# First half's statistics and turns moved into the end of attention, with filler matmuls in TensorE's pauses: a two-layer transformer kernel on Trainium2

## The chip, the cores and the metric

The kernel runs on one core of one Trainium2 chip. The metric is the device time of one execution in microseconds (us), as the median of several runs. One execution was also recorded by the hardware profiler, and all rows below are from it.

## What is computed

Two layers on x of 2 x 512 tokens with 256 channels. Each layer normalises x, computes an attention and a mixture of experts from the same normalised tokens, and adds both to x:

```python
xn = _layernorm(x, axis=-1)
x = x + _L0_attn_ref(xn, ...) + _L0_ffn_ref(xn, ...)   # causal softmax attention, 16 heads on 4 kv heads; 16 experts, top 4, hidden 448
xn = _layernorm(x, axis=-1)
x = x + _L1_attn_ref(xn, ...) + _L1_ffn_ref(xn, ...)   # linear attention, elu + 1; 8 experts, top 2, hidden 128, and a shared expert
```

This document is about the seam between them: the last head group of layer 0's attention, its output projection, the sum, and the layer norm `(x - mean) / sqrt(var + 1e-5)` from which layer 1's queries, keys and values are made.

## The kernel before

The kernel is written in one block per engine (`sync`, `gpsimd`, `scalar`, `vector`, `tensor`), and each engine runs its instructions in the order in which they are written; semaphores tie them together. The 1024 tokens are 8 tiles of 128, four in each batch half (`TPS` is 4). `acc` holds x and the sums, `xn` normalised tiles (and, at the end of layer 0, the attention's output per token), `xT` tiles turned so that channels are on partitions. `ps` is PSUM with 8 banks.

The order of layer 0 comes from one list, `mixed_steps`, which PE, ACT and DVE all walk through; each takes the kinds of items that concern it. Attention has 8 groups (4 kv heads of 2 halves). In each group there are 16 `prob` items (scores turned, then the exponential on ACT, written to `pT`), after every fourth a `causal` item (DVE masks the diagonal block), then `value` (PE), and at the end `out` (PE turns `oT`, DVE divides by the row sums into `xn`, `o_norm`). The expert tiles of layer 0 are woven among them. Behind the last expert tile 32 slots are left: slots 0 to 15 hold group 7's `prob` items with `causal` items in slots 4, 8 and 12; slot 16 holds its last `causal`, slot 17 its last `value` and slot 22 its `out`. Beside slot 2 stands `turn_first` (PE turns the first half's attention output in `turn_output(0)`, DVE copies it to `xT`) and beside slot 8 `project_first` (`project_output(0)`: 8 matmuls with `wo0`, two passes each in the trace, into banks 6 and 7).

After the list, PE runs `turn_output(1)` and `project_output(1)` for the second half, then `transpose_x(1, 0)`, which turns the first half's newly normalised tiles (banks 6 and 7, which must have been added first: `wo_add`), and then layer 1's queries and keys (`query_block`, `key_block`). ACT copies the second half's turned output (L766), takes the root `sqrt_var(1)` (L631, with a table load ahead, as exponential and root are in different tables), and copies the turned `xT` (L635). DVE runs, for the first half, `add_and_measure(0)` and `(1)` (L827 adds two tiles of projected output to `acc`, L833 takes statistics), then `root(1)`: aggregation (L843), the variance plus epsilon (L845, `var_ready`), the wait for ACT's root (`std_ready`), its reciprocal with one Newton step (L848 to L852); then `scale` (L856) writes `xn` tile by tile, and `evacuate_xT` (L861) copies half of `xT`. The same follows for the second half.

The sums that L827 adds to are in DRAM: POOL scatters every expert tile onto `m0y` (L617), and SP loads it back into `acc` in four pieces once the last has landed (L452, semaphores `back`).

The order of the list around its end:

```python
    left = rest[taken:]
    beside = {2: [("turn_first",)], 8: [("project_first",)]}
    for n, slot in enumerate(left):
        items += beside.get(n, []) + slot
```

Of the kernel before, what the change touches and what calls it, by code (L numbers as in the profile page):

```python
# [33 lines left out]
P = 128  # L34
# [43 lines left out]
def mixed_steps(m, groups, tps):  # L78

    rest = []
    for step in range(-2, groups + 1):
        for i in range(16):
            slot = []
            if 0 <= step < groups:
                slot.append(("prob", step, i))
            if step + 2 < groups:
                slot.append(("score", step + 2, i))
            if 0 <= step < groups and i % 4 == 0 and i:  # L100
                slot.append(("causal", step, i // 4 - 1))
            if step >= 1 and i == 0:
                slot.append(("causal", step - 1, tps - 1))
            if 0 <= step < groups and i % 4 == 2 and i > 4:
                slot.append(("value", step, i // 4 - 1))
            if step >= 1:
                if i == 1:
                    slot.append(("value", step - 1, tps - 1))
                if i == 6:
                    slot.append(("out", step - 1))  # L110
            if i == 4 and 0 <= step + 1 < groups:
                slot.append(("send", step + 1))
            if i == 9 and 0 <= step + 1 < groups:
                slot.append(("fetch", step + 1))
            if i == 1 and 0 <= step + 1 < groups:
                slot.append(("neg", step + 1))
            rest.append(slot)
    items = [("rows", 0)]
    along = (1, 1, 1, 0)
    taken = 0  # L120
    for t in range(m.tiles + 1):
        for n, piece in enumerate((([("gate", t)] if t < m.tiles else []) + ([("rows", t + 1)] if t + 1 < m.tiles else []),
                                   [("up", t), ("hidden", t)] if t < m.tiles else [],
                                   [("down", t - 1)] if t else [],
                                   [("turn", t)] if t < m.tiles else [])):
            items += piece
            for slot in rest[taken:taken + along[n]]:
                items += slot
            taken += along[n]
    left = rest[taken:]  # L130

    beside = {2: [("turn_first",)], 8: [("project_first",)]}
    for n, slot in enumerate(left):
        items += beside.get(n, []) + slot
    return items
# [9 lines left out]
def build(nc, a, out):  # L145
# [4 lines left out]
    TPS = S // P  # L150
# [17 lines left out]
    with ExitStack() as ctx:  # L168
# [459 lines left out]
        def _(act):  # L628
# [91 lines left out]
            for kind, *which in steps0:  # L720
# [9 lines left out]
                elif kind == "turn":  # L730
                    t, = which
                    act.wait_ge(m.h_ps, t + 1)
                    at_least(act, m.y_ps, t)
                    nc.scalar.copy(hT[0:m.HP, t % 2], ps[0:m.HP, 7, :].rearrange("p (b n) -> p b n", n=P)).then_inc(m.hT_sb, 1)  # L734
                elif kind == "send":

                    g, = which
                    act.wait_ge(nmax_ready, 2 * (g + 1))
                    act.dma_start(nmax_dram[g].rearrange("w i n -> i w n"), nmax[:, :, g % 2, :].bitcast(F32)).then_inc(nmax_out, 16)
                elif kind == "fetch":  # L740

                    g, = which
                    b, kv = divmod(g, KV)
                    act.wait_ge(nmax_out, 16 * (g + 1))
                    act.dma_start(qa[96:100, 2 * kv:2 * kv + 2, b * S:(b + 1) * S].bitcast(F32),
                                  nmax_dram[g].rearrange("w (s pair t) n -> (w s) pair (t n)", s=2, pair=2)).then_inc(nmax_in, 16)
                elif kind == "prob":
                    g, i = which
                    kb, j = divmod(i, GRP)
                    n = g * 16 + i  # L750
                    act.wait_ge(st_ps, n + 1)
                    at_least(act, pv_used, g * TPS + kb - 1)
                    if n == 0:
                        for some, count in zip(q_in, Q_IN):
                            act.wait_ge(some, count)
                    nc.scalar.activation(pT[:, kb % 2, j, kb * P:S], ps[:, 1 + n % 2, kb * P:S], ACT.Exp).then_inc(p_sb, 1)  # L756
                elif kind == "value" and which[1] == TPS - 1:
                    g = which[0]
                    act.wait_ge(pv_used, TPS * (g + 1))
                    if g >= 2:  # L760
                        act.wait_ge(s_ps, unit_of["out", g - 2] + 1)
                    nc.scalar.copy(oT[:, g % 2, :], ps[:, 3, :]).then_inc(o_sb, 1)

            for c in range(CC):
                act.wait_ge(ot_ps, CC + c + 1)
                nc.scalar.copy(xT[:, c, S:2 * S], ps[:, 4 + c, :]).then_inc(ot_sb, 1)  # L766
            sqrt_var(1, slice(0, TPS))
            evacuate_xT(1, 0)
            sqrt_var(2, slice(TPS, NT))
            def exp_min(n, src):  # L770
# [43 lines left out]
        def _(dve):  # L814
# [22 lines left out]
                add_attention(i)  # L837
                statistics(slice(2 * i, 2 * i + 2))

            def root(n, tiles):  # L840

                for t in range(tiles.start, tiles.stop):
                    last = nc.vector.bn_aggr(mv[:, t, :], bn[:, t, :])  # L843
                link(last)
                nc.vector.tensor_scalar(rstd[:, 0, tiles], mv[:, tiles, 1], EPS_LN, None, ALU.add).then_inc(var_ready, 1)  # L845
                dve.wait_ge(std_ready, n + 1)

                link(nc.vector.reciprocal(rstd[:, 2, tiles], rstd[:, 1, tiles]))  # L848
# [1 line left out]
                link(nc.vector.tensor_tensor(rstd[:, 3, tiles], rstd[:, 3, tiles], rstd[:, 0, tiles], ALU.mult))  # L850
                link(nc.vector.tensor_scalar(rstd[:, 3, tiles], rstd[:, 3, tiles], -0.5, 1.5, ALU.mult, ALU.add))
                link(nc.vector.tensor_tensor(rstd[:, 2, tiles], rstd[:, 2, tiles], rstd[:, 3, tiles], ALU.mult))  # L852

            def scale(tiles):
                for t in range(tiles.start, tiles.stop):
# [189 lines left out]
            for kind, *which in steps0:  # L1045
# [53 lines left out]
                elif kind == "turn_first":  # L1099
                    for c in range(CC):  # L1100
                        dve.wait_ge(ot_ps, c + 1)
                        nc.vector.tensor_copy(xT[:, c, 0:S], ps[:, 4 + c, :]).then_inc(ot_sb, 1)

            add_and_measure(0)
            add_and_measure(1)
            root(1, slice(0, TPS))
            scale(slice(0, TPS))
            evacuate_xT(1, 0)
            add_and_measure(2)
# [94 lines left out]
        def _(pe):  # L1204
# [26 lines left out]
            def turn_output(b):  # L1231

                for c in range(CC):
                    for t in range(TPS):
                        last = nc.tensor.transpose(ps[:, 4 + c, t * P:(t + 1) * P], xn[:, b * TPS + t, c * P:(c + 1) * P], ident[:])
                    last.then_inc(ot_ps, 1)

            def project_output(b):
                pe.wait_ge(ot_sb, CC * (b + 1))
# [150 lines left out]
            for kind, *which in steps0:  # L1390
# [107 lines left out]
                elif kind == "project_first":  # L1498
                    pe.wait_ge(w_in1, 64)
                    pe.wait_ge(m0.hT_sb, m0.tiles)  # L1500
                    pe.wait_ge(m0.y_sb, m0.tiles)
                    project_output(0)

            pe.wait_ge(o_norm, G)
            pe.wait_ge(o_sb, G)
            pe.wait_ge(ot_sb, CC)
            turn_output(1)
            project_output(1)

            def shared_expert(b, part):  # L1510
# [15 lines left out]
                    last = mm_(ps[:, K1_BANKS[t], :], xT[:, c, t * P:(t + 1) * P], wkv1[:, c, :], start=c == 0, stop=c == CC - 1)  # L1526
                last.then_inc(k1_ps, 1)

            pe.wait_ge(wo_add, 2)
            transpose_x(1, 0)  # L1530
            pe.wait_ge(xT_act, 3)
            pe.wait_ge(xT_dve, 3)
            query_block(0)
# [128 lines left out]
```

## Time and profile before

| | us |
|---|---|
| median of 3 runs | 522.13 (522.03, 522.13, 523.77) |
| the profiled execution's own time | 523.88 |
| its span on the core | 522.1 |
| TensorE matmul busy in it | 465.7 (89%) |
| VectorE busy | 277.1 (53%) |
| ScalarE busy | 182.8 (35%) |
| GpSimd busy | 221.4 (42%) |

The mean granted clock of TensorE was 0.958 of full speed. In the views PE is TensorE's matmuls, PEld its weight loads, DVE VectorE, ACT ScalarE, POOL GpSimd, SP SyncE. A matmul on 32-bit floats is recorded as two instructions, so the eight of a projection stand as x16. Times in the views are from the span's start; what ended an engine's idle time stands in brackets behind a row.

### The profile page before, as it was taken

The page shows a single profiled execution, that of the slowest core. Times are in us where ns is not written, and L with a number is a line of the kernel's source. Part 1 is how long each engine was busy: PE and PEld are TensorE (multiplying, and loading weights), DVE is VectorE, ACT ScalarE, POOL GpSimd, SP SyncE. Part 2 cuts the span into 40 slices and gives each one's busy share as a digit, 9 for nine tenths or more (in the row PEclk, how much of TensorE's full clock was granted, in tenths as well). Part 3 has the DMA queues.
Part 4 walks back from the last instruction along what each step waited for, and adds up shares of the span by engine and source line. Part 5 has one row for each costly group of instructions (what it writes and reads, how often), then busy time and mean ns, then how long its engine had stood idle before and what let it go on. Part 6 is the DMA issues. An engine that isn't in the chain of part 4 may idle for free.

```text
span 522.1 us, 7956 instructions
## 1 busy us (share of the span) xinstructions
PE 465.7 (89%) x2275; PEld 309.3 (59%) x2275; DVE 277.1 (53%) x893; ACT 182.8 (35%) x423; POOL 221.4 (42%) x210
## 2 busy tenths in 40 slices
PE   2990899999999999999999999999996999999950
PEld 2350476666666666666666666666654546788830
DVE  8695254545545545545445555444335658735535
ACT  3650122223334334334334334334343453124420
POOL 5003365565455455455454455444210001776550
PEclk9995799999999999999999999999996999999985
DMA  8789987355552444452534422212154130333227
GB/s 230 255 194 152 227 252 210 73 148 146 148 148 41 131 97 110 129 146 43 138 81 110 135 42 37 40 20 25 20 142 151 36 127 7 105 101 93 82 80 241
DMA packets 33047, 61.27 MB, mean 117 GB/s; under 512 B 7632, under 2 KB 22352, under 8 KB 32944
## 3 DMA queue, kind: packets, MB, share of 16 engines
q1 hardware_dynamic: 19792, 42.12, 27.1%
q0 software_dynamic: 12736, 18.39, 18.1%
q8 instruction: 22, 0.36, 0.3%
q10 hardware_dynamic: 480, 0.26, 0.2%
q14 instruction: 17, 0.14, 0.1%
HBM read 42.38 MB, written 14.17 MB: 108 GB/s over the span
## 4 chain that ended last, share of the span: by engine, by line
PE 83%; DVE 10%; DMA 3%; issue 1%; ACT 1%; POOL 0%; SPq 0%; POOLq 0%; DVEq 0%
PE ps L1411 27%; PE ps L1431 16%; PE ps L1422 4%; PE ps L1483 4%; PE ps L1291 4%; PE ps L1450 4%; PE ps L1471 3%; PE ps L1526 3%; DMA xg<-m0x,m0ids 2%; PE ps L1398 2%; PE ps L1305 2%; PE ps L1242 2%; PE ps L1220 1%; PE ps L1520 1%; DVE work L966 1%
## 5 line engine op out<-in xcount | busy, mean ns | idle before, releaser
L1411 PE MATMUL ps<-m0wug,xgT 128*128 x376 | 160.0, 548 | 0.7 <-ACT xgT L648 0.7
L617 POOL DMA_INDIRECT m0y<-vf,m0dest x47 | 78.9, 1678 | 121.6 <-DVE vf L1063 104.2
L1070 DVE CUSTOM_DVE_ANT_0 xT<-ps,mask_qk 128x128 f32<-128x128 f32 (+3 forms) x128 | 62.1, 485 | 87.9 <-PE ps L1450 87.9
L756 ACT ACTIVATE pT<-ps 128x512 f32<-128x512 f32 (+3 forms) x128 | 56.1, 442 | 123.9 <-PE ps L1471 123.8
L1431 PE MATMUL ps<-m0wd,hT 112*128 x376 | 90.1, 382 | 0.0
L1411 PEld LDWEIGHTS ps<-m0wug,xgT 128*128 128x128 f32 x376 | 66.1, 192 | 40.0 <-issue 39.3
L1431 PEld LDWEIGHTS ps<-m0wd,hT 112*128 112x128 f32 x376 | 68.9, 190 | 13.5 <-issue 5.1
L585 POOL DMA_INDIRECT xg<-m0x,m0ids x47 | 46.2, 984 | 67.6 <-DVE m0ids L975 33.3
L590 POOL DMA_INDIRECT m0w_row<-m0w,m0w_at x47 | 44.9, 956 | 15.6 <-issue 13.1
L585 POOL DMA_INDIRECT later<-m1x,m1ids x23 | 21.9, 950 | 65.6 <-DVE m1ids L975 58.9
L1063 DVE TENSOR_SCALAR vf<-ps,m0w_row 128x256 f32<-128x256 f32 x47 | 22.7, 484 | 44.3 <-PE ps L1431 44.3
L734 ACT COPY hT<-ps 112x512 f32<-112x512 f32 x47 | 27.5, 585 | 51.1 <-PE ps L1422 50.5
L1056 DVE SCALAR_TENSOR_TENSOR work<-work,ps 128x448 f32<-128x448 f32 x47 | 29.2, 621 | 24.8 <-DVE work L1051 13.6
L729 ACT ACTIVATE work<-ps 128x448 f32<-128x448 f32 x47 | 25.6, 544 | 45.3 <-PE ps L1411 45.3
L648 ACT COPY xgT<-ps 128x256 f32<-128x256 f32 x70 | 25.8, 369 | 28.6 <-PE ps L1398 14.4
L1398 PEld LDWEIGHTS ps<-ident,xg 128*128 128x128 f32 x94 | 13.4, 144 | 32.4 <-issue 19.9
L1471 PE MATMUL ps<-qa,ka 128*128 128x512 f32 (+3 forms) x64 | 31.8, 496 | 0.9 <-ACT pT L756 0.8
L1471 PE MATMUL ps<-qa,kup 128*128 128x512 f32 (+3 forms) x64 | 31.8, 497 | 0.5 <-ACT pT L756 0.4
L1051 DVE SCALAR_TENSOR_TENSOR work<-work,ps 128x448 f32<-128x448 f32 x47 | 28.9, 614 | 5.0 <-ACT work L729 5.0
L1398 PE MATMUL ps<-ident,xg 128*128 128x128 f32 x94 | 18.5, 279 | 12.4 <-DMA xg<-m0x,m0ids 12.4
L1422 PE MATMUL ps<-ident,work 128*112 128x128 f32 x188 | 28.5, 274 | 0.0
L620 POOL DMA_INDIRECT m1y<-vf,m1dest x23 | 22.1, 961 | 14.1 <-DVE vf L1005 13.2
(248 smaller groups left out, 641.4 us busy)
## 6 DMA issues: line engine op xcount, KB each, us to landing
m0wug<-in_wug SPq DMA_DIRECT2D x16, 896.0 KB
m0wd<-in_wd SPq DMA_DIRECT2D x16, 448.0 KB
qa<-q_parts SPq DMA_DIRECT2D x24, 128.0 KB, 13.2
m0wug<-in_wug SPq DMA_DIRECT2D x1, 2048.0 KB, 10.9
pT<-m1y SPq DMA_DIRECT2D x8, 256.0 KB, 4.9
acc<-in_x SPq DMA_DIRECT2D x2, 512.0 KB, 4.1
qa<-kup SPq DMA_DIRECT2D x2, 512.0 KB, 6.6
m0x<-xn SPq DMA_DIRECT2D x1, 1024.0 KB, 8.5
```

Source lines behind the costliest of these rows:

```text
L585: pool.indirect_dma_start(out=target, out_offset=None, in_=m.x_dram, in_offset=bass.IndirectOffsetOnAxis(ap=m.ids[:, n:n + 1], axis=0)).th ...
L590: pool.indirect_dma_start(out=m.w_row[:, n:n + 1], out_offset=None, in_=m.w_dram, in_offset=bass.IndirectOffsetOnAxis(ap=m.w_at[:, n:n + 1 ...
L617: pool.indirect_dma_start(out=m.y_dram, out_offset=to, in_=ysb[:, n % YBUF, :], in_offset=None, compute_op=ALU.add).then_inc(m.y_out[0], 16)
L756: nc.scalar.activation(pT[:, kb % 2, j, kb * P:S], ps[:, 1 + n % 2, kb * P:S], ACT.Exp).then_inc(p_sb, 1)
L1051: nc.vector.scalar_tensor_tensor(out=ga[:, t % 2, :], in0=th[:, t % 2, :], scalar=1.0, in1=ps[:, 4, 0:m.H], op0=ALU.add, op1=ALU.mult).the ...
L1056: nc.vector.scalar_tensor_tensor(out=hh[:, t % 2, :], in0=ga[:, t % 2, :], scalar=0.5, in1=ps[:, 5, 0:m.H], op0=ALU.mult, op1=ALU.mult).th ...
L1070: nc.vector.tensor_tensor_reduce(xT[:, 0, 0:L], ps[:, 0, 0:L], mask_qk[:, S - L:S], 1.0, NEG, ALU.add, ALU.max, rowmax[:, g, i:i + 1]).the ...
L1398: last = nc.tensor.transpose(ps[:, 6, c * P:(c + 1) * P], xg[:, t % XBUF, c * P:(c + 1) * P], ident[:])
L1411: last = mm_(ps[:, bank, 0:m.H], xgT[:, t % 2, c, :], m.wug[:, bass.ds(slot, 1), c, part, :].rearrange("p a n -> p (a n)"), start=c == 0, ...
L1422: last = nc.tensor.transpose(ps[0:m.HP, 7, b * P:(b + 1) * P], hh[:, t % 2, b * m.HP:(b + 1) * m.HP], ident[:])
L1431: last = mm_(ps[:, 6, 0:D], hT[0:m.HP, t % 2, b, :], m.wd[:, bass.ds(slot_d, 1), b, :].rearrange("p a n -> p (a n)"), start=b == 0, stop=b ...
L1471: mm_(ps[:, 1 + n % 2, kt * P:S], keys[:, kv, k0:k0 + P], qa[:, h // 2, k0:(b + 1) * S], start=True, stop=True).then_inc(st_ps, 1)
```

## The change

Three things, all at the end of layer 0.

- `root` is split into `variance` (aggregation, epsilon, `var_ready`) and `invert` (the wait for `std_ready` and five small steps). Two new items stand in the list: `measure_first` beside slot 9 (DVE: both adds and statistics of the first half, and `variance`), and `root_first` beside slot 17 (ACT: `sqrt_var(1)`; DVE: `invert`). The code behind the list loses them.
- On PE, `transpose_x(1, 0)` moves from behind `project_output(1)` to ahead of it.
- `keep_running(n)` multiplies the constant ones matrix with itself n times, bf16, 128 columns, into bank 4, whose content nobody reads: 14 times beside slot 16, 16 times beside slot 22, and 14 times behind the list.

```diff
--- before.py
+++ after.py
@@ -129,7 +129,9 @@
             taken += along[n]
     left = rest[taken:]
 
-    beside = {2: [("turn_first",)], 8: [("project_first",)]}
+
+    beside = {2: [("turn_first",)], 8: [("project_first",)], 9: [("measure_first",)],
+              16: [("running", 14)], 17: [("root_first",)], 22: [("running", 16)]}
     for n, slot in enumerate(left):
         items += beside.get(n, []) + slot
     return items
@@ -754,6 +756,8 @@
                         for some, count in zip(q_in, Q_IN):
                             act.wait_ge(some, count)
                     nc.scalar.activation(pT[:, kb % 2, j, kb * P:S], ps[:, 1 + n % 2, kb * P:S], ACT.Exp).then_inc(p_sb, 1)
+                elif kind == "root_first":
+                    sqrt_var(1, slice(0, TPS))
                 elif kind == "value" and which[1] == TPS - 1:
                     g = which[0]
                     act.wait_ge(pv_used, TPS * (g + 1))
@@ -764,7 +768,6 @@
             for c in range(CC):
                 act.wait_ge(ot_ps, CC + c + 1)
                 nc.scalar.copy(xT[:, c, S:2 * S], ps[:, 4 + c, :]).then_inc(ot_sb, 1)
-            sqrt_var(1, slice(0, TPS))
             evacuate_xT(1, 0)
             sqrt_var(2, slice(TPS, NT))
             def exp_min(n, src):
@@ -837,12 +840,14 @@
                 add_attention(i)
                 statistics(slice(2 * i, 2 * i + 2))
 
-            def root(n, tiles):
-
+            def variance(tiles):
                 for t in range(tiles.start, tiles.stop):
                     last = nc.vector.bn_aggr(mv[:, t, :], bn[:, t, :])
                 link(last)
                 nc.vector.tensor_scalar(rstd[:, 0, tiles], mv[:, tiles, 1], EPS_LN, None, ALU.add).then_inc(var_ready, 1)
+
+            def invert(n, tiles):
+
                 dve.wait_ge(std_ready, n + 1)
 
                 link(nc.vector.reciprocal(rstd[:, 2, tiles], rstd[:, 1, tiles]))
@@ -850,6 +855,10 @@
                 link(nc.vector.tensor_tensor(rstd[:, 3, tiles], rstd[:, 3, tiles], rstd[:, 0, tiles], ALU.mult))
                 link(nc.vector.tensor_scalar(rstd[:, 3, tiles], rstd[:, 3, tiles], -0.5, 1.5, ALU.mult, ALU.add))
                 link(nc.vector.tensor_tensor(rstd[:, 2, tiles], rstd[:, 2, tiles], rstd[:, 3, tiles], ALU.mult))
+
+            def root(n, tiles):
+                variance(tiles)
+                invert(n, tiles)
 
             def scale(tiles):
                 for t in range(tiles.start, tiles.stop):
@@ -1100,10 +1109,13 @@
                     for c in range(CC):
                         dve.wait_ge(ot_ps, c + 1)
                         nc.vector.tensor_copy(xT[:, c, 0:S], ps[:, 4 + c, :]).then_inc(ot_sb, 1)
-
-            add_and_measure(0)
-            add_and_measure(1)
-            root(1, slice(0, TPS))
+                elif kind == "measure_first":
+                    add_and_measure(0)
+                    add_and_measure(1)
+                    variance(slice(0, TPS))
+                elif kind == "root_first":
+                    invert(1, slice(0, TPS))
+
             scale(slice(0, TPS))
             evacuate_xT(1, 0)
             add_and_measure(2)
@@ -1234,6 +1246,11 @@
                     for t in range(TPS):
                         last = nc.tensor.transpose(ps[:, 4 + c, t * P:(t + 1) * P], xn[:, b * TPS + t, c * P:(c + 1) * P], ident[:])
                     last.then_inc(ot_ps, 1)
+
+            def keep_running(n):
+
+                for _ in range(n):
+                    mm_(ps[:, 4, 0:P], onesb[:], onesb[:], start=True, stop=True)
 
             def project_output(b):
                 pe.wait_ge(ot_sb, CC * (b + 1))
@@ -1500,11 +1517,17 @@
                     pe.wait_ge(m0.hT_sb, m0.tiles)
                     pe.wait_ge(m0.y_sb, m0.tiles)
                     project_output(0)
-
+                elif kind == "running":
+                    n, = which
+                    keep_running(n)
+
+            keep_running(14)
             pe.wait_ge(o_norm, G)
             pe.wait_ge(o_sb, G)
             pe.wait_ge(ot_sb, CC)
             turn_output(1)
+            pe.wait_ge(wo_add, 2)
+            transpose_x(1, 0)
             project_output(1)
 
             def shared_expert(b, part):
@@ -1526,8 +1549,6 @@
                     last = mm_(ps[:, K1_BANKS[t], :], xT[:, c, t * P:(t + 1) * P], wkv1[:, c, :], start=c == 0, stop=c == CC - 1)
                 last.then_inc(k1_ps, 1)
 
-            pe.wait_ge(wo_add, 2)
-            transpose_x(1, 0)
             pe.wait_ge(xT_act, 3)
             pe.wait_ge(xT_dve, 3)
             query_block(0)
```

PE, from the last exponential's scores on; before (L1471 is `prob`, L1483 `value`, L1491 `out`, L1235 `turn_output`, L1242 `project_output`, L1211 `transpose_x`):

```order
L1471 MATMUL ps<-qa,kup 128x128 [waits p_sb]
L1483 MATMUL ps<-pT,vaug 32x128 [waits p_causal]
L1483 MATMUL ps<-pT,vaug 32x128 x3
L1491 MATMUL ps<-ident,oT 128x128 [waits o_sb,o_norm]
L1491 MATMUL ps<-ident,oT 128x128 x3
L1235 MATMUL ps<-ident,xn 128x128 [waits ot_sb,o_sb,o_norm]
L1235 MATMUL ps<-ident,xn 128x128 x7
L1242 MATMUL ps<-wqo,xT 128x256 [waits ot_sb]
L1242 MATMUL ps<-wqo,xT 128x256 x7
L1211 MATMUL ps<-ident,xn 128x128 [waits xn_ready,wo_add]
```

PE, the same place in the changed kernel (L1488 `prob`, L1500 `value`, L1508 `out`, L1247 `turn_output`, L1253 `keep_running`, L1223 `transpose_x`):

```order
L1488 MATMUL ps<-qa,kup 128x128 [waits p_sb]
L1253 MATMUL ps<-onesb 128x128 x14
L1500 MATMUL ps<-pT,vaug 32x128 [waits p_causal]
L1500 MATMUL ps<-pT,vaug 32x128 x3
L1253 MATMUL ps<-onesb 128x128 x16
L1508 MATMUL ps<-ident,oT 128x128 [waits o_sb,o_norm]
L1508 MATMUL ps<-ident,oT 128x128 x3
L1253 MATMUL ps<-onesb 128x128 x14
L1247 MATMUL ps<-ident,xn 128x128 [waits ot_sb,o_sb,o_norm]
L1247 MATMUL ps<-ident,xn 128x128 x7
L1223 MATMUL ps<-ident,xn 128x128 [waits xn_ready,wo_add]
```

Three batches of ones stand in it, and `transpose_x` follows `turn_output` at once; `project_output` comes behind its last tile.

DVE, from the causal step of slot 8 on; before (L1098 is `causal`, L1087 and L1089 `out`):

```order
L1098 TENSOR_TENSOR pT<-pT,causal 128x4x128 [waits p_sb] x3
L1087 RECIPROCAL rsum<-ps 128x16 [waits s_ps]
L1089 TENSOR_TENSOR xn<-ps,rsum 128x64 [waits dve_c]
L1089 TENSOR_TENSOR xn<-ps,rsum 128x64 x3
L827 TENSOR_TENSOR acc<-ps,acc 128x512 [waits wo_ps,m0back0]
L833 BN_STATS bn<-acc 128x6 [waits wo_add]
L833 BN_STATS bn<-acc 128x6
L827 TENSOR_TENSOR acc<-ps,acc 128x512 [waits wo_ps,m0back1,dve_c]
L833 BN_STATS bn<-acc 128x6 [waits wo_add]
```

DVE in the changed kernel (L1107 `causal`, L830 and L836 the add and the statistics, L845 and L847 `variance`, L853 `invert`):

```order
L1107 TENSOR_TENSOR pT<-pT,causal 128x4x128 [waits p_sb]
L830 TENSOR_TENSOR acc<-ps,acc 128x512 [waits wo_ps,m0back0]
L836 BN_STATS bn<-acc 128x6 [waits wo_add]
L836 BN_STATS bn<-acc 128x6
L830 TENSOR_TENSOR acc<-ps,acc 128x512 [waits wo_ps,m0back1,dve_c]
L836 BN_STATS bn<-acc 128x6 [waits wo_add]
L836 BN_STATS bn<-acc 128x6
L845 BN_AGGR mv<-bn 128x2 [waits dve_c]
L845 BN_AGGR mv<-bn 128x2 x3
L847 TENSOR_SCALAR rstd<-mv 128x4 [waits dve_c]
L1107 TENSOR_TENSOR pT<-pT,causal 128x4x128 [waits p_sb] x2
L853 RECIPROCAL rstd<-rstd 128x4 [waits std_ready]
```

Two causal steps and `out` stood between slot 8's causal step and the adds; now the adds and `variance` stand ahead of two causal steps.

ACT, from group 7's last exponentials on; before (L756 exponential, L762 copy of `oT`, L766 copies of the turned output):

```order
L756 ACTIVATE pT<-ps 128x128 [waits pv_used,st_ps] x4
L762 COPY oT<-ps 128x512 [waits s_ps,pv_used]
L766 COPY xT<-ps 128x512 [waits ot_ps] x2
L631 ACT_TABLE_LOAD
L631 ACTIVATE rstd<-rstd 128x4 [waits var_ready]
L635 COPY xT<-ps 128x512 [waits xT_ps]
```

ACT in the changed kernel (L758 exponential, L766 copy of `oT`, L770 copies of the turned output):

```order
L758 ACTIVATE pT<-ps 128x128 [waits pv_used,st_ps] x4
L633 ACT_TABLE_LOAD
L633 ACTIVATE rstd<-rstd 128x4 [waits var_ready]
L766 COPY oT<-ps 128x512 [waits s_ps,pv_used]
L770 COPY xT<-ps 128x512 [waits ot_ps] x2
L637 COPY xT<-ps 128x512 [waits xT_ps]
```

The table load and the root moved from behind three copies to ahead of them.

## Rows read from the trace of the kernel before

**Rows 1.** Page, chain shares by engine; below, a piece of the chain: start, us, what.

```profile
PE 83%; DVE 10%; DMA 3%; issue 1%; ACT 1%; POOL 0%; SPq 0%; POOLq 0%; DVEq 0%
...
438.48 1.40 DVE work L966 x8
```

**Rows 2.** Chain of waits in order of time, 394 to 425 us.

```profile
397.52 0.27 DVE rsum L1087
...
401.13 6.53 PE ps L1242 x16
407.66 0.89 PE ps L1211 x8
...
409.41 3.67 PE ps L1520 x8
...
416.51 0.87 PE ps L1211 x8
```

**Rows 3.** Busy time by windows: window, us, busy per engine, PEclk, DMA share, GB/s.

```profile
393.00:396.60 3.60, 1.48 (x19) 0.64 (x19) 0.92 (x2) 1.22 (x4) 0.00 (x0) 1.00 1.03 397
396.60:399.00 2.40, 1.40 (x7) 1.00 (x7) 1.44 (x6) 0.00 (x0) 0.00 (x0) 0.50 0.27 103
401.00:406.00 5.00, 4.87 (x12) 3.88 (x13) 3.09 (x16) 1.57 (x3) 0.00 (x0) 0.50 0.00 0
407.50:409.40 1.90, 1.03 (x9) 0.81 (x8) 0.83 (x2) 0.58 (x1) 0.00 (x0) 1.00 0.00 0
```

**Rows 4.** First half's turns, copies (timeline: start, us, engine, line) and projection (chain).

```profile
381.31 1.09 PE L1235 MATMUL ps<-ident,xn 128*128 128x128 f32 x8
...
382.00 1.29 DVE L1102 COPY xT<-ps 128x512 f32<-128x512 f32 x2 [1.11 <-PE ps L1235]
...
385.71 0.66 PE L1491 MATMUL ps<-ident,oT 128*128 128x128 f32 x4
...
386.55 3.45 PE ps L1242 x16
```

**Rows 5.** Timeline of DVE, causal step before last and the first half's measuring.

```profile
392.53 0.69 DVE L1098 TENSOR_TENSOR pT<-pT,causal 128x512 f32<-128x512 f32 x1 [4.62 <-ACT pT L756]
...
399.85 0.69 DVE L827 TENSOR_TENSOR acc<-ps,acc 128x512 f32<-128x512 f32 x1
400.57 0.75 DVE L833 BATCH_NORM_STATS2 bn<-acc 128x6 f32<-128x256 f32 x2
...
401.77 0.17 DVE L845 TENSOR_SCALAR rstd<-mv 128x4 f32<-128x4 f32 x1
```

**Rows 6.** Tile acc, 380 to 412 us: duration of issues, first and last start, landing.

```profile
L452 SPq DMA_DIRECT2D acc<-m0y x4: 377/469/472, 385.1 to 386.5; - x4
...
DMA to landing us min/median/max: 2.7/3.6/4.5
```

**Rows 7.** Timeline of ACT: last exponential, copy of oT, table load, root.

```profile
394.21 0.28 ACT L756 ACTIVATE pT<-ps 128x128 f32<-128x128 f32 x1 [0.85 <-PE ps L1471]
395.76 0.58 ACT L762 COPY oT<-ps 128x512 f32<-128x512 f32 x1 [1.27 <-PE ps L1483]
...
401.10 1.28 ACT L631 ACT_TABLE_LOAD   x1
402.39 0.20 ACT L631 ACTIVATE rstd<-rstd 128x4 f32<-128x4 f32 x1
```

**Rows 8.** Timeline of PE: pauses in brackets at attention's end; eight multiplications of the ones.

```profile
23.72 0.43 PE L1255 MATMUL ps<-m0member,onesb 128*128 128x128 bf16 x8
...
395.27 0.42 PE L1483 MATMUL ps<-pT,vaug 128*32 128x128 f32 x8 [1.09 <-DVE pT L1098]
396.49 0.99 PE L1491 MATMUL ps<-ident,oT 128*128 128x128 f32 x4 [0.80 <-ACT oT L762]
398.49 1.97 PE L1235 MATMUL ps<-ident,xn 128*128 128x128 f32 x8 [1.00 <-DVE xn L1089]
```

**Rows 9.** Timeline of DVE: second half's last add, and the scaling of its tiles.

```profile
410.68 0.69 DVE L827 TENSOR_TENSOR acc<-ps,acc 128x512 f32<-128x512 f32 x1
...
414.06 1.38 DVE L856 TENSOR_SCALAR xn<-acc,mv,rstd 128x256 f32<-128x256 f32 x4
```

## The prediction, made before the changed kernel ran

> **What bounds the kernel now.** I read the page's chain first: TensorE holds 83% of what ended last [rows 1], so a change counts where it shortens TensorE's own queue, or a wait that TensorE ends. Then the chain between the end of attention and the second layer's queries [rows 2]. After the last head's normalisation (its reciprocal starts at 397.52), TensorE turns the second half's output, ScalarE copies it, TensorE projects it for 6.53 us from 401.13, then turns the first half's normalised tiles from 407.66 (0.89), and waits for their copies until 409.41, where the queries start. Third, the granted clock [rows 3]: 1.00 up to 396.6, 0.50 (the lower level, 1.2 GHz) behind it, with 0.50 over the whole of 401 to 406, and 1.00 again at 407.5. In the 3.6 us before it fell the engine was busy for 1.48 us. The same instructions at the full level stand a little earlier, for the first half [rows 4]: 16 projection matmuls take 3.45 us in the chain, the eight turns of attention's output 1.09, the four turns of oT 0.66. So about three microseconds of the late stretch are the clock and about two are order.
>
> **What moves on VectorE.** The first half's two adds, four statistics, four aggregations and the add of epsilon go ahead of the causal step before last. That step starts at 392.53, after 4.62 us idle [rows 5], so VectorE is free from 387.9. The inputs: the four loads of the sums are issued from 385.1 to 386.5 and land after 2.7 to 4.5 us [rows 6], which puts the first two at 390.0 or earlier (second issue about 385.5, plus 4.5). The second pair of the first projection is there at 386.55 + 3.45 = 390.0 [rows 4]. From the second add to the end of L845 before: 399.85 to 401.94 = 2.09 us [rows 5]. Moved: 390.05 + 2.09 = 392.14, which is 0.39 us before the causal step wants the engine. The first add and its statistics (0.69 + 0.75) fit between about 388.3 and 390. Cost 0, hidden by ScalarE's exponentials; if the second load or the first projection came x us later, only x - 0.39 would reach the causal step, and everything behind it.
>
> **The root on ScalarE.** It now stands between the last exponential and the copy of oT. The exponential ends at 394.49; the table load takes 1.28 and the root 0.20 [rows 7]. 394.51 + 1.28 + 0.21 = 396.00, so the copy of oT starts at 396.02 where it started at 395.76: **0.26 us later**. The number of table loads is the same, since the second root found the table in place before as well. The five small VectorE steps of the inversion take 402.63 to 403.60, 0.97 us: from 396.04 to 397.0 they lie beside the turn of oT, ahead of the reciprocal at 397.4. Cost 0.
>
> **The ones.** 44 bf16 matmuls of 128 columns, 14, 16 and 14, in TensorE's three last pauses of attention. The pauses before are 1.09, 0.80 and 1.00 us [rows 8]; the second grows by the 0.26 above. The nearest row for one of them are the eight L1255 matmuls, which multiply the same ones with 576 columns in all: 0.43 us including the latency of the last (0.18 by its neighbour), 0.25 to 0.43 us per 576 columns, at the full level. That gives 14 of them (1792 columns) 0.78 to 1.34 us, and 16 of them 0.89 to 1.53. I take the lower end, because the latency is paid once in a row of matmuls: 0.8, 0.9, 0.8, all inside their pauses, cost 0. At the upper end they overrun the pauses by 0.25 + 0.47 + 0.34, together 1.1 us. The Trainium skill, "TensorE: Matmul & The Clock Gate", section "Back-to-back issue gap", has about 81 ns for such a matmul in a real stream. By that they would take 1.13, 1.30 and 1.13 us and cost some 0.4 us, which would make the sum 5.2 instead of 5.6.
>
> **What the path becomes, if the clock stays at 1.00.**
> - Copy of oT at 396.02, out at 396.61, turns at 396.75, 0.66 long, so the reciprocal starts at 397.44 instead of 397.52: 0.08 gained.
> - Reciprocal and products take 0.92 (397.52 to 398.44 [rows 2, 8]), then turn_output(1) at 398.41. At full clock the first evacuation can start 0.69 us behind (382.00 against 381.31 [rows 4]). ScalarE's two copies are 0.59 each, so ot_sb is complete at 398.41 + 0.69 + 1.20 + 0.04 = 400.34. Before it was 398.49 to 401.13, 2.64 us; now 1.93: 0.71 gained.
> - The first half's turns: VectorE scales its four tiles in 1.38 us [rows 9], 398.40 to 399.78, TensorE turns tile by tile, done by 400.15. That is inside ScalarE's copies, so it costs 0 there, and the 1.75 us from 407.66 to 409.41 leave the path, since the copies of xT now lie beside the projection: 1.75 gained.
> - Projection 3.45 instead of 6.53: 3.08 gained.
>
> Sum 0.08 + 0.71 + 1.75 + 3.08 = **5.62 us**; the queries start at 403.8 instead of 409.41.
>
> **Does it reach the end?** From 409.41 TensorE runs queries and keys without a pause until its next turns at 416.51. These need the second half's tiles. From the start of its add for the last pair (410.68) to the end of the scaling (415.44) VectorE needed 4.76 us [rows 9]. In the changed kernel that add waits for the projection's last pair at 403.8, so the tiles are there at 408.6, and TensorE comes for them at 403.8 + 7.1 = 410.9: 2.3 us to spare. Behind it the chain is TensorE almost to 438.48, where VectorE's place_ids sets it for 1.40 us [rows 1], and that work follows from TensorE's logits, so it shifts too. SP's store of xn and the last weights come earlier for the same reason. I see nothing with a time of its own.
>
> **The sum against the times.** The profiled execution took 523.88 us (span 522.1, so 1.8 around it). 523.88 - 5.62 = 518.26. The median before is 522.13, 1.75 lower, and two of the three runs stand there. If what differs between runs is how long the clock stays low, the changed kernel does not have it and comes out near 518.3; if it is something else, near 516.5. The first is the nearer to what the rows show, since the low stretch spans just the longest item of the path. I forecast **518.0**.
>
> **Rival 1: the clock falls all the same, later.** Between 396.8 and 400.3 the changed queue holds, besides 14 ones, only turns: four of oT, eight of the output, eight of xn. Whether turns hold the clock up no row of before tells, as they only stand among matmuls (at 381.31) or in the low stretch. Then the projection runs at 0.50, 6.53 from 400.3 to 406.9, a gain of 2.5 us: 521.3 on the profiled time, 519.6 on the median. With the clock back halfway, 519 to 520. The Trainium skill says in "TensorE: Matmul & The Clock Gate", section "Part 4: PE-mode transpose", that a transpose doesn't count as busy in the way a matmul does; by that this rival would be the likelier one. I give it 0.27.
>
> **Rival 2, on the other side: the ones stand in the way.** If the clock falls at 396.6 as before, the third batch runs at half rate, 1.5 to 2.7 us in a pause of 1.00. Out's turns end at 397.74, ones at 399.25, turn_output to 401.24, xn's turns now ahead of the projection at half rate (2.0) to 403.2, the projection 6.53 to 409.8, against 409.41 before: 0.4 us slower, 1.6 with the upper price: 524.3 to 525.5. It decides on whether the third batch outlasts its pause and the clock stays low over the whole projection; if it returns after some 5.7 us of unbroken work as before (401.13 to about 406.8), 2 us are gained instead. Against it: with the ones the engine is busy for about 3 of those 3.6 us, where it was for 1.48. 0.10, of which 0.03 is slower.
>
> **Rival 3: a wait takes the place.** VectorE's add waits for the sums, and the causal step queues behind it. The margin is 0.39 us against a landing spread of 1.8 us [rows 6]. Late by a microsecond, it costs 0.6: 518.6 to 519. 0.07.
>
> **How the numbers follow.** The forecast has 0.56, 516.3 to 518.9. Range: the forecast's lower end less a little, up to rival 1 on the profiled time: 516.2 to 521.5, which leaves out the slower case and the tails. Faster by over 0.5% (what a measurement of this kernel can tell from no change; below 519.5): all of the forecast, rival 3 and a third of rival 1: 0.72. Within: 0.25. Slower: 0.03.
>
> **What would show it.** Right: PEclk 1.00 from 393 to 404; the second projection near 3.5 us, as the first; the table load between the last exponential and oT's copy, which starts some 0.3 us late; statistics at about 388 to 392 and the causal step at 392.5; queries near 403.8, with no gap ahead of the second half's turns. Wrong: 0.50 anywhere in 397 to 404; a batch of ones longer than 1 us with the next real matmul right behind it; VectorE's causal step waiting on nothing but its own queue.

## The result

| | median, us | runs | ratio to before, 95% interval |
|---|---|---|---|
| before | 522.08 | 4 | |
| changed | 517.60 (514.04 to 518.96) | 4 | 0.9895 [0.9861, 0.9930] |

4.5 us faster; 518.0 was forecast. The profiled execution of the changed kernel took 517.38 us (span 515.6, mean clock 0.969), 6.50 less than that of before. All its line numbers are those of the changed file.

The chain of waits of the changed kernel through the same place, to be held against [rows 2] (start, us, what):

```profile
391.51 0.96 PE ps L1500 x8
392.47 0.41 PE ps L1488
392.88 1.52 PE ps L1253 x14
394.40 0.59 PE ps L1500 x8
394.99 1.07 PE ps L1253 x16
396.06 0.46 PE ps L1508 x4
...
396.60 0.27 DVE rsum L1096
...
397.57 1.09 PE ps L1247 x8
398.66 0.87 PE ps L1223 x8
399.53 3.58 PE ps L1259 x16
403.11 3.43 PE ps L1543 x8
```

The projection (L1259) takes 3.58 us instead of 6.53, the first half's turns (L1223) stand ahead of it, and the queries (L1543) follow at once. But two batches of ones (L1253) are in the chain, where the forecast had none, and the first of them took 1.52 us there. The granted clock tells why (window, us, busy time per engine PE, PEld, DVE, ACT, POOL, then clock, DMA share, GB/s), as in [rows 3]:

```profile
388.40:391.80 3.40, 2.40 (x18) 1.15 (x21) 2.65 (x9) 2.03 (x7) 0.00 (x0) 0.98 0.94 295
391.90:395.00 3.10, 3.10 (x32) 2.02 (x25) 0.92 (x3) 1.76 (x3) 0.00 (x0) 0.50 1.03 398
395.10:399.00 3.90, 3.61 (x47) 3.43 (x46) 2.67 (x13) 1.28 (x3) 0.00 (x0) 1.00 0.12 44
399.40:403.00 3.60, 3.60 (x19) 3.19 (x18) 2.14 (x4) 0.58 (x1) 0.00 (x0) 1.00 0.00 0
```

The clock fell here too, to the 1.2 GHz level, and earlier than before: ahead of the ones, at about 391.7, after 3.4 us in which the engine was busy for 2.40. It was back at about 395.1, and stayed for the turns and the projection. The timeline of ScalarE, against [rows 7], and of VectorE, against [rows 5]:

```profile
392.92 0.28 ACT L758 ACTIVATE pT<-ps 128x128 f32<-128x128 f32 x1 [1.33 <-PE ps L1488]
393.21 1.28 ACT L633 ACT_TABLE_LOAD   x1
394.50 0.20 ACT L633 ACTIVATE rstd<-rstd 128x4 f32<-128x4 f32 x1
395.05 0.58 ACT L766 COPY oT<-ps 128x512 f32<-128x512 f32 x1 [0.34 <-PE ps L1500]
```

```profile
388.37 0.69 DVE L830 TENSOR_TENSOR acc<-ps,acc 128x512 f32<-128x512 f32 x1 [0.28 <-PE ps L1259]
...
390.30 0.17 DVE L847 TENSOR_SCALAR rstd<-mv 128x4 f32<-128x4 f32 x1
...
390.76 0.69 DVE L1107 TENSOR_TENSOR pT<-pT,causal 128x512 f32<-128x512 f32 x1 [0.30 <-ACT pT L758]
```

In this trace the copy of oT waits 0.34 us for TensorE (L1500), not for the root. On VectorE the second add starts with TensorE's projection, not with the loads of the sums; variance ends 0.29 us ahead of the causal step, which still waits for ScalarE.

**A yardstick.** For all kernels I take the distance from the start of the first projection (slot 8) to the start of the queries, both in the timeline of PE. It is 409.41 - 386.39 = 23.02 before and 402.94 - 384.62 = 18.32 changed: 4.70 gained. From the queries to the end of the span both have the same: 522.1 - 409.41 = 112.69 and 515.6 - 402.94 = 112.66. The remaining 1.77 of the traces' difference lies ahead of the first projection, where no edit reaches; more on it below.

### The profile page after: what moved, and what is told of

It reads as the page before. It is cut to its first block, busy times and chain, and to the rows that moved or that the text cites. A ratio compares the mean times of both kernels' runs of the same rounds, so it can differ in the third digit from the quotient of the medians.

```text
span 515.6 us, 8045 instructions
## 1 busy us (share of the span) xinstructions
PE 466.6 (90%) x2319; PEld 310.1 (60%) x2319; DVE 277.3 (54%) x893; ACT 182.9 (35%) x423; POOL 221.4 (43%) x210
## 4 chain that ended last, share of the span: by engine, by line
PE 84%; DVE 10%; DMA 3%; issue 1%; ACT 1%; POOL 0%; SPq 0%; POOLq 0%; DVEq 0%
PE ps L1428 28%; PE ps L1448 16%; PE ps L1439 4%; PE ps L1500 4%; PE ps L1308 4%; PE ps L1467 4%; PE ps L1488 3%; PE ps L1549 3%; PE ps L1415 2%; PE ps L1322 2%; DMA xg<-m0x,m0ids 2%; PE ps L1232 2%; PE ps L1259 1%; DVE work L975 1%; PE ps L1620 1%; PE ps L1543 1%
## 5 line engine op out<-in xcount | busy, mean ns | idle before, releaser
L758 ACT ACTIVATE pT<-ps 128x512 f32<-128x512 f32 (+3 forms) x128 | 56.1, 442 | 124.4 <-PE ps L1488 124.3
L1488 PE MATMUL ps<-qa,ka 128*128 128x512 f32 (+3 forms) x64 | 31.8, 496 | 0.9 <-ACT pT L758 0.8
L1488 PE MATMUL ps<-qa,kup 128*128 128x512 f32 (+3 forms) x64 | 32.0, 500 | 0.5 <-ACT pT L758 0.4
```

Source lines behind the costliest of these rows:

```text
L1488: mm_(ps[:, 1 + n % 2, kt * P:S], keys[:, kv, k0:k0 + P], qa[:, h // 2, k0:(b + 1) * S], start=True, stop=True).then_inc(st_ps, 1)
```

## Experiments

| kernel | clock in attention's end and projection | distance | less than 22.95 | median | median against its own before |
|---|---|---|---|---|---|
| before, and again | 0.50 from 396.6 to 406.8, and from 395.9 to 406.1 | 23.02, 22.87 | | 522.08 | |
| changed | 0.50 for about 3.4 us, then 1.00 | 18.32 | 4.6 | 517.60 | -4.5 |
| changed again | 1.00 | 17.32 | 5.6 | 516.16 | -6.2 |
| without ones, and again | 0.50 for some 7 us | 19.64, 19.93 | 3.2 | 518.71 | -3.2 |
| ones alone | 1.00 | 19.24 | 3.7 | 518.88 | -3.0 |
| turns for ones | 1.00 | 17.31 | 5.6 | 516.62 | -5.3 |
| 35 more ones | 1.00 | 17.87 | 5.1 | 517.05 | -4.8 |
| 12 more ones | 1.00 | 17.31 | 5.6 | 516.69 | -5.7 |
| ones doubled | 1.00 | 18.79 | 4.2 | 518.53 | -3.9 |
| turns behind | 1.00 | 19.22 | 3.7 | 518.79 | -3.6 |

22.95 is the mean of the two traces of before. Timings of one kernel spread over 3 us and more, so that many intervals overlap; the distances repeat to a few tenths wherever the clock did the same, and the medians follow them within 0.8 us in every row. The verdicts below rest on distances, with the medians as a second witness.

A distance comes from one trace, but the mean granted clock of a whole execution is known for the other runs too. It was 0.955 to 0.967 in 43 runs of before (mean 0.960), 0.957 to 0.965 in 12 without ones (0.962), and 0.964 to 0.976 in the 57 of all kernels with filler in the three pauses (0.970). Ten microseconds at half clock lower the mean of such a run by 0.010, seven by 0.007. So the low stretches of the traces stand for their kernels.

### Without the ones

```diff
     beside = {2: [("turn_first",)], 8: [("project_first",)], 9: [("measure_first",)],
-              16: [("running", 14)], 17: [("root_first",)], 22: [("running", 16)]}
+              17: [("root_first",)]}
...
-            keep_running(14)
             pe.wait_ge(o_norm, G)
```

> The changed kernel without its 44 ones. Theory A (the ones bring the clock back ahead of the projection, the new order alone is worth less): the clock falls in attention's last steps and the second projection runs partly or wholly at half rate; it starts near 18 us behind the first projection's start, takes 5 to 6.5 us instead of 3.6, and the time is 519.7 to 522.0. Rival B (the order alone did it, the clock would have come back by itself over the longer unbroken work): the projection takes under 4.5 us and the time is within 1 us of the changed kernel's 517.6.

Measured: 518.71 us, ratio 0.9949 [0.9927, 0.9972], better than the 519.7 to 522.0 of A, and 1.1 us from the changed kernel's 517.60, a little more than B allowed. Windows of this kernel:

```profile
390.00:393.80 3.80, 1.82 (x19) 0.85 (x19) 1.42 (x3) 2.67 (x8) 0.00 (x0) 1.00 1.01 376
394.50:399.90 5.40, 4.33 (x20) 3.93 (x20) 2.37 (x11) 1.17 (x2) 0.00 (x0) 0.50 0.15 55
400.70:403.70 3.00, 3.00 (x15) 2.64 (x15) 1.58 (x4) 0.10 (x1) 0.00 (x0) 1.00 0.03 5
```

The clock falls, but comes back 0.6 us into the projection, which takes 3.94 us in the timeline. Both theories have a part: without ones the clock falls, and it returns sooner than before: 16.5 us behind the first projection's start (400.6 against 384.11), where before it took 20.4 (406.8 against 386.39). The new order gives TensorE unbroken work from 396.5 on, 12.4 us behind that start, where before it began with the projection, 14.7 us behind it (401.13). To see whether that was chance, the same kernel once more:

> The changed kernel without ones once more, one look, to see whether the clock's return in the middle of the second projection was chance: in the first trace the distance was 19.6 and the projection took 3.9 us. Theory A: the clock falls again, and the distance is anywhere between 18.5 and 22, by the moment of its return.

519.73 us in one run, distance 19.93, projection 4.69 us:

```profile
395.20:402.60 7.40, 6.18 (x25) 5.57 (x26) 3.33 (x13) 1.76 (x4) 0.00 (x0) 0.54 0.13 51
402.70:405.00 2.30, 2.30 (x12) 2.04 (x11) 1.39 (x3) 0.00 (x0) 0.00 (x0) 1.00 0.03 7
```

Its distance lies inside what A allowed, and the picture is the same: the clock is back 17.6 us behind the first projection's start (402.7 against 385.11), later than in the first trace but sooner than before. The new order alone is worth 3.2 us, nearly as much as the ones alone. That an earlier return of the clock is part of it rests on two traces of either kernel.

### Before, once more

The kernel before, unchanged.

> The kernel before once more, one look. In its first trace the queries start 23.0 us behind the first projection's start, with half clock over nearly all of the second projection. Theory A (the clock falls in attention's last steps in every run, only the moment varies): half clock again over at least half of that projection, distance 21 to 23.5. Rival (the first trace was an unlucky one): the projection at full clock, distance near 19.2, and then the ones have little to give.

523.54 us in one run, distance 22.87. The projection in the chain of this trace:

```profile
400.91 6.28 PE ps L1242 x16
```

Half clock over nearly all of it, as in the first trace. The low stretch of before is not an accident of one trace.

### The ones alone

```diff
-    beside = {2: [("turn_first",)], 8: [("project_first",)]}
+    beside = {2: [("turn_first",)], 8: [("project_first",)], 16: [("running", 14)], 22: [("running", 16)]}
...
+            keep_running(14)
             pe.wait_ge(o_norm, G)
             pe.wait_ge(o_sb, G)
             pe.wait_ge(ot_sb, CC)
```

> The kernel before with the 44 ones added at the same places and nothing moved. Theory A: full clock over the second projection, about 3 us gained there, 0.5 to 0.9 us lost where the first batch runs at half rate ahead of attention's last values: 519 to 520. Rival B: the ones only delay attention's last steps: 522 to 523.

518.88 us, 0.9941 [0.9919, 0.9963]; clock 1.00 in every window from 385 to 410. Timeline of PE:

```profile
393.55 0.95 PE L1240 MATMUL ps<-onesb 128*128 128x128 bf16 x14
394.80 0.43 PE L1487 MATMUL ps<-pT,vaug 128*32 128x128 f32 x8 [0.29 <-DVE pT L1098]
395.16 1.07 PE L1240 MATMUL ps<-onesb 128*128 128x128 bf16 x16
396.06 0.61 PE L1495 MATMUL ps<-ident,oT 128*128 128x128 f32 x4
396.50 0.94 PE L1240 MATMUL ps<-onesb 128*128 128x128 bf16 x14
397.67 1.09 PE L1235 MATMUL ps<-ident,xn 128*128 128x128 f32 x8 [0.22 <-DVE xn L1089]
399.49 3.72 PE L1246 MATMUL ps<-wqo,xT 128*128 128x256 f32 x16 [0.73 <-ACT xT L766]
```

The projection is at 3.72, and the first and third batch leave 0.29 and 0.22 us of their pauses: the delay that A allowed for did not come, since the clock was up, and the median is just below A's 519 to 520. Against 22.95 this is 3.71 us from the clock alone.

### Turns in place of ones

```diff
-                for _ in range(n):
-                    mm_(ps[:, 4, 0:P], onesb[:], onesb[:], start=True, stop=True)
+                for _ in range(n // 2):
+                    nc.tensor.transpose(ps[:, 4, 0:P], ident[:], ident[:])
```

> The changed kernel with every two ones replaced by one turn of the 32-bit identity (7, 8 and 7 of them, two passes each, the same columns). It settles whether turns hold the clock up. Theory A (turns count like matmuls): as the changed kernel, 517 to 518.5, the second projection near 3.6 us. Rival D (they don't, as the Trainium skill has it in 'TensorE: Matmul & The Clock Gate', section 'Part 4: PE-mode transpose'): as without ones, projection 5 us or more, and a time at or above that of the kernel without ones.

516.62 us, 0.9902 [0.9868, 0.9936], below A's 517 to 518.5, with the projection at 3.72 in the timeline and a distance of 17.31. Windows of this kernel:

```profile
390.90:393.70 2.80, 2.50 (x29) 1.94 (x25) 1.20 (x4) 2.24 (x4) 0.00 (x0) 1.00 1.05 407
393.70:397.20 3.50, 3.19 (x28) 2.87 (x27) 2.50 (x11) 1.07 (x2) 0.00 (x0) 1.00 0.23 83
```

From 393.7 to 397.2 TensorE does nothing but 32-bit turns, 3.19 us of 3.5, and the clock stays at 1.00. By the Trainium skill ("TensorE: Matmul & The Clock Gate", section "Part 4: PE-mode transpose") turns don't count as a matmul does; this trace does not agree, at least for 32-bit turns after a stretch at full clock. With it falls the ground of the prediction's first rival.

### More ones, earlier

```diff
+              9: [("measure_first",), ("running", 5)],
+              10: [("running", 5)], 11: [("running", 5)], 12: [("running", 5)],
+              13: [("running", 5)], 14: [("running", 5)], 15: [("running", 5)], 16: [("running", 14)], ...
```

> The changed kernel with 35 more ones, five in each of the slots 9 to 15, so that the short pauses between the exponentials are filled as well. Theory A (the missing 0.9 us of the gain is the stretch at half clock from 391.9 to 395.1, and that stretch came from the pauses before it): the clock stays at 1.00, the first batch takes 0.9 instead of 1.7 us, 516.5 to 517. Rival C (five ones, 0.3 us, are longer than those pauses, each delays the scores behind it): the clock stays up, but the time is 518 or more.

517.05 us, 0.9916 [0.9891, 0.9941], clock 1.00, distance 17.87. The time is at A's upper end and below C's 518, but the steps became longer, as C had it. From the first scores behind the first projection to the value step of slot 14 it took 391.67 - 387.73 = 3.94 us here, and 390.34 - 386.71 = 3.63 with turns for ones; from there to the last value step 2.23 and 1.99. Together that is 0.55, the whole difference in distance. Fewer of them:

```diff
+              9: [("measure_first",), ("running", 2)],
+              10: [("running", 2)], 12: [("running", 4)], 13: [("running", 2)], 14: [("running", 2)], 16: [("running", 14)], ...
```

> The changed kernel with 12 more ones (2 in slots 9, 10, 13 and 14, 4 in slot 12) instead of the 35 of the earlier run, which kept the clock up but made attention's last steps 0.55 us longer. Theory C (that length was the ones overrunning short pauses): attention's last steps as without them, the clock 1.00 in the trace, the queries 17.3 to 17.5 us behind the first projection's start, median 516.3 to 516.9. Rival: so few don't hold the clock in every run, and the median is that of the changed kernel.

516.69 us, 0.9913 [0.9888, 0.9937], distance 17.31, and 390.49 - 386.87 = 3.62 for the same steps: the length is gone, as C said. Whether twelve ones hold the clock in every run can't be told from one trace, as the changed kernel without them shows:

### The changed kernel again

> The changed kernel itself once more, for the same chip and the same runs of before as the others. If the half-clock stretch in attention's last steps comes and goes from run to run, this trace may not have it; without it the queries start 17.3 us behind the first projection's start, with it 18.3. Median 516.5 to 518, between the kernel with turns for ones (516.62) and the one with ones alone (518.88).

516.16 us, 0.9907 [0.9880, 0.9934], a little below the expected 516.5 to 518. Chain, windows and two rows of ScalarE's timeline of this trace:

```profile
393.23 0.42 PE ps L1500 x8
393.65 1.00 PE ps L1253 x16
394.65 0.58 PE ps L1508 x4
...
395.32 0.27 DVE rsum L1096
...
396.29 1.09 PE ps L1247 x8
397.38 0.87 PE ps L1223 x8
398.25 3.57 PE ps L1259 x16
401.83 3.43 PE ps L1543 x8
```

```profile
391.00:395.00 4.00, 3.47 (x52) 2.61 (x52) 1.71 (x7) 2.56 (x6) 0.00 (x0) 1.00 1.02 393
395.00:399.00 4.00, 3.71 (x36) 3.36 (x35) 2.86 (x10) 1.66 (x3) 0.00 (x0) 1.00 0.08 27
```

```profile
393.76 0.20 ACT L633 ACTIVATE rstd<-rstd 128x4 f32<-128x4 f32 x1
393.87 0.57 ACT L766 COPY oT<-ps 128x512 f32<-128x512 f32 x1
```

The same program, and this time the clock did not fall. Distance 17.32, against the 17.40 of the prediction (23.02 - 5.62). The first batch of ones has left the chain. The second is still in it, but costs nothing: from the last value step to oT's turns it takes 394.58 - 393.23 = 1.35 us here and 394.35 - 392.99 = 1.36 in the first trace without ones.

So the low stretch of the first trace comes and goes, and costs 1.0 us when it comes. Why is open. The work ahead of it does not decide it: the same stretch of scores and values, 3.4 us with 2.40 of them busy, stands at 1.00 in this trace (388.13 to 391.53), and of the ten traces in which no filler stands in that stretch, those of before included, the clock fell at its end in this kernel's first one alone.

### Ones doubled

```diff
-              16: [("running", 14)], 17: [("root_first",)], 22: [("running", 16)]}
+              16: [("running", 28)], 17: [("root_first",)], 22: [("running", 32)]}
...
-            keep_running(14)
+            keep_running(28)
```

> The changed kernel with 28, 32 and 28 ones. At full clock a batch of 14 took 0.95 us from first start to last end and leaves 0.30 us of its pause. 14 more are 0.8 us: the three batches then overrun their pauses by about 0.5, 0.6 and 0.5 us. Theory A: 1.5 to 1.7 us slower than the changed kernel, 518.8 to 519.5. Rival: the clock never falls with so many and gives back up to 1 us of it, about 518.

518.53 us, 0.9928 [0.9906, 0.9951], clock 1.00, distance 18.79, 1.47 more than the 17.32 of the changed kernel at the same clock. Timeline of PE:

```profile
391.10 1.74 PE L1253 MATMUL ps<-onesb 128*128 128x128 bf16 x28
392.77 0.42 PE L1500 MATMUL ps<-pT,vaug 128*32 128x128 f32 x8
393.13 1.96 PE L1253 MATMUL ps<-onesb 128*128 128x128 bf16 x32
394.92 0.61 PE L1508 MATMUL ps<-ident,oT 128*128 128x128 f32 x4
395.37 1.73 PE L1253 MATMUL ps<-onesb 128*128 128x128 bf16 x28
```

28 take 1.74 where 14 take 0.95, so one costs 56 ns at full clock. TensorE has no idle time left here, and A holds in the distance; the median, 518.53, lies between the rival's 518 and A's 518.8. Past the pause nearly all of each one is paid. The second pause was full already, and from the last value step to oT's turns it now takes 394.92 - 392.77 = 2.15 us instead of 1.35: 0.80 for 16 more. The first and third pause had 0.30 and 0.29 us left, and 14 more in each cost 0.42 and 0.30.

### Turns behind the projection

```diff
-            pe.wait_ge(wo_add, 2)
-            transpose_x(1, 0)
             project_output(1)
...
+            pe.wait_ge(wo_add, 2)
+            transpose_x(1, 0)
             pe.wait_ge(xT_act, 3)
```

> The changed kernel with transpose_x(1, 0) back behind the second projection; early statistics, early root and ones stay. Theory A (the two microseconds of order come from the turns and their copies standing beside other work): the projection starts at the same distance, the queries 1.6 to 1.8 us later than with the turns ahead, at full clock; about 518.5 to 519.5. Rival B (the early statistics alone give it): within 0.5 us of the changed kernel.

518.79 us, 0.9921 [0.9888, 0.9954], distance 19.22, 1.90 more. The chain of this trace:

```profile
397.28 1.08 ACT xT L770 x2
...
398.40 3.72 PE ps L1259 x16
402.12 0.89 PE ps L1223 x8
...
403.04 0.70 DVE xT L870
...
403.87 3.67 PE ps L1541 x8
```

The turns and VectorE's copy are back between projection and queries. With ones alone the distance was 19.24, so early statistics and an early root give nothing by themselves: 0.02 us, as the projection starts 0.18 later behind the delayed copy of oT and the queries follow its start 0.20 sooner. They are what lets the turns stand ahead, since the turns read the normalised tiles. The two parts add up: 3.71 for the ones alone and 1.90 for the turns are 5.61, and the changed kernel at full clock gained 5.63. The order without ones gained 3.2, 1.3 more than 1.90, as there the clock also came back sooner.

## Why the prediction was right, and where not

The time was right, 518.0 against 517.6, inside a range of 516.2 to 521.5. How near it came is partly luck: the same program had a median of 516.16 the second time, just below that range and nearer to 522.13 - 5.62 = 516.5, the other value that the prediction weighed. Of the signs that the prediction named, one of being wrong came up in the first trace: a batch of ones longer than 1 us with the next real matmul right behind it. The terms against the trace in which the clock stayed at 1.00, and against the first one:

| step | forecast | changed again | changed, first trace |
|---|---|---|---|
| first projection to the reciprocal | 0.08 | 0.16 | -0.85 |
| output's turns to the projection | 0.71 | 0.82 | 0.83 |
| projection and what followed it | 4.83 | 4.72 | 4.72 |
| sum | 5.62 | 5.70 | 4.70 |

- **The statistics under the exponentials, cost 0:** right. The causal step waits for ScalarE in all traces; the slack was 0.39 by forecast and 0.29 measured. The add was held by TensorE's projection in all nine traces with the adds moved, never by the loads of the sums, so rival 3 did not occur.
- **The root, 0.26 us:** mis-sized, and small. From the last value step to the copy of oT took 0.49 before and 393.87 - 393.23 = 0.64 in the second trace: 0.15. The copy starts 0.11 us behind the root's start, where I had it wait for the root's 0.20 to end.
- **The ones, "all inside their pauses, cost 0":** this is the step that failed in the first trace. I had the clock falling, if at all, at or behind the pauses that the ones fill. It fell ahead of them, at 391.7, and then the first batch ran at half rate: 1.72 us instead of 0.95. The last value step came 394.33 - 391.51 = 2.82 us behind the one before, against 1.99 in the second trace, and that 0.83 is most of the missing 1.0. At full clock the step held: the batches took 0.95, 1.07 and 0.94 us for a forecast 0.8, 0.9 and 0.8, and cost nothing. One more costs 56 ns, the lower end. The Trainium skill's 81 ns ("Back-to-back issue gap" of "TensorE: Matmul & The Clock Gate") do not agree with these 56, for a matmul that loads the same ones each time.
- **Turns beside ScalarE's copies, 1.75 us; projection at full clock, 3.08 us:** right, together 4.72 of 4.83; the projection took 3.57 in the chain instead of 3.45. ScalarE's two copies ahead of it took 1.07 instead of 1.20, and so the second line came out at 0.82 and not 0.71. Each was shown by itself: turns put back cost 1.90, ones alone gave 3.71.
- **Nothing late behind it:** right. The rest of the kernel is 112.7 us in both. The second half's tiles were ready at 408.0, and TensorE came for them at 409.8, 1.8 us later (forecast 2.3).
- **Rival 1**, that the turns let the clock fall: the clock held over pure turns in the kernel made for it. **Rival 2**, ones in the way at half rate: its mechanism did occur in the first trace, at the first batch, where I had put it at the third, and it cost 1 us of the gain; the projection was at full clock again.
- **The median against the trace.** I took before's profiled time to be longer than its median because of the low clock. The second trace of before has the same low stretch and 523.54 us. In 43 other runs of it the six with the lowest mean clock, 0.955, took 522.9 to 525.8 us, and the six at 0.963 or more 519.8 to 521.9, so part of the spread goes with the clock. That it is the clock at this place is not shown, and the traces differ ahead of the seam as well.

**What stays open.** In the three traces of before and of ones alone, the first gathered rows come to TensorE at 52.9 to 53.2 us, in the nine others at 50.2 to 51.5. No instruction there differs. The wait is the gather itself: it takes 11.5 to 12.0 us in the chains of those three, and 8.3 to 9.3 in those of the changed kernel's two traces and the first without ones. The medians don't show these 2 us: they follow the distances alone (the ones alone should be 3.7 faster and are 3.0, the kernel without ones 3.2 and is 3.2). What it is stays open.

## What to carry to other kernels

Pauses on TensorE can cost more than themselves: behind three of 0.8 to 1.1 us the clock was at half here, and the matmuls that followed took nearly twice as long. So read the granted clock beside the chain, and compare the same instructions at either level. Filler in a pause was free up to the pause's length; past it nearly all of each filler matmul was paid, and a batch took 1.8 times as long when the clock was already down. Useful work moved ahead helps beside the filler: turns drawn ahead of a long projection took 1.9 us off the path at full clock, and without filler the clock came back sooner with them. What that needed was earlier statistics, worth nothing by themselves.

## What the runs showed that I had not expected

- 32-bit turns alone held TensorE's clock at full rate for 3.5 us (3.19 us busy).
- The same program had a low stretch of about 3.4 us in one trace and none in another, with the same 2.40 us of work in the 3.4 ahead of it.
- ScalarE's copy of oT is recorded from 393.87 in the second trace of the changed kernel, while the root ahead of it on the same engine runs from 393.76 for 0.20 us: two independent instructions of ScalarE overlap by 0.09.
- A stretch of pure filler and turns at full occupancy (7.00 of 7.00 us busy, ones doubled) cost 1.47 us for its 44 more matmuls, and gave nothing back.
